# Second cross attention of a fused decoder: three products, one copy and the residual in another order

## The diff under test

Four places move. The copy of the values goes from ahead of the normalisation on ScalarE to behind the copy of the turned, normalised rows. The maxima product number 3 (the heads of group 2) is now made and copied behind the last turned pair of group 1, and that pair stands ahead of the score step 13; the order of the banks follows. The maxima product number 4 (group 3) goes ahead of the last turned pair of group 2. The residual, four products of 128 columns with the identity, goes behind the last two steps of sums, and four clock products follow it in place of six.

```diff
--- before.py
+++ after.py
@@ -319,7 +319,7 @@
             return g + 2
 
         SLOTS = [("m", 0)] + [("t", u) for u in range(4)] + [("m", 1)] + [("t", u) for u in range(4, 8)]
-        SLOTS += [("m", 2)] + [("t", u) for u in range(8, 14)] + [("m", 3)] + [("t", u) for u in range(14, 24)]
+        SLOTS += [("m", 2)] + [("t", u) for u in range(8, 16)] + [("m", 3)] + [("t", u) for u in range(16, 24)]
         LAST_BANKS = (0, 1, 3, 7, 4, 5, 2, 3)
 
         def slot_bank(kind, n):
@@ -1060,9 +1060,9 @@
             e_turned(1, 2)
             e_scores(12)
             e_weigh(1, 0)
+            e_turned(1, 3)
             e_scores(13)
             e_maxima(3)
-            e_turned(1, 3)
             e_scores(14)
             e_weigh(1, 1)
             e_turned(2, 0)
@@ -1072,8 +1072,8 @@
             e_weigh(1, 3)
             e_turned(2, 2)
             e_weigh(2, 0)
+            e_maxima(4)
             e_turned(2, 3)
-            e_maxima(4)
             e_weigh(2, 1)
             e_turned(3, 0)
             e_turned(3, 1)
@@ -1083,12 +1083,12 @@
             e_turned(3, 3)
             e_weigh(3, 0)
             e_weigh(3, 1)
+            e_weigh(3, 2)
+            e_weigh(3, 3)
             pe.wait_ge(S["bias_xb"], nth(BIASED, "e"))
             for i in range(NT):
                 mm(pb(i, 0, D), ident, XB[:, i * D:(i + 1) * D], last=False)
-            e_weigh(3, 2)
-            e_weigh(3, 3)
-            keep_clock(5, 6)
+            keep_clock(5, 4)
             pe.wait_ge(S["e_otc"], 1)
             for k in range(2):
                 mm(pb(4 + k, 0, N), W1E[:, k * D:(k + 1) * D], OET[:, :]).then_inc(S["e_h"], 1)
@@ -1317,13 +1317,13 @@
             A(PTD[:, N:2 * N], pb(1, 0, N), ACT.Copy).then_inc(S["d_ptc_act"], 1)
 
 
+            normalise("e")
+            act.wait_ge(S["norm_xt"], nth(LAYERS, "e"))
+            A(XF[:, 0:P], pb(7, 0, P), ACT.Copy).then_inc(S["e_xf"], 1)
             act.wait_ge(S["e_constants"], 2)
             act.wait_ge(S["e_v"], 1)
             A(VE[:, :].rearrange("p (m c) -> p m c", c=BY)[:, :, 0:EY], pb(1).rearrange("p (m c) -> p m c", c=EY),
               ACT.Copy).then_inc(S["e_vc"], 1)
-            normalise("e")
-            act.wait_ge(S["norm_xt"], nth(LAYERS, "e"))
-            A(XF[:, 0:P], pb(7, 0, P), ACT.Copy).then_inc(S["e_xf"], 1)
             act.wait_ge(S["e_kprep"], 1)
             for g in range(GY):
                 act.wait_ge(S["e_q"], g + 1)
@@ -1351,8 +1351,6 @@
                 for n in range(2 * JY if g < GY - 1 else JY):
                     if g == 0 and n % JY == 0:
                         e_with_maxima(n // JY)
-                    if g == 1 and n == 6:
-                        e_with_maxima(3)
                     u = 2 * JY * g + n
                     k, j = turned_part(u)
                     act.wait_ge(S["e_st"], u + 1)
@@ -1360,8 +1358,8 @@
                         act.wait_ge(S["e_u"], MT * (g - 1) + 2 * (k + 1))
                     A(PTE[k][:, 2 * j * N:(2 * j + 2) * N], pb(slot_bank("t", u)), ACT.Exp,
                       scale=1.0 / math.sqrt(EY)).then_inc(S["e_exp"], 1)
-                if g == 0:
-                    e_with_maxima(2)
+                if g < 2:
+                    e_with_maxima(g + 2)
             act.wait_ge(S["e_u"], MT * (GY - 1))
             probs = PTE[1][:, :].rearrange("p (j q n) -> p j q n", q=2, n=N)
             for q in range(2):
```

## The program it belongs to

```python
# L1_xattn: 16 heads of width 8, 256 image rows, 512 text rows
q = (x @ Wq + bq).reshape(B, N, 16, 8)
k = (y @ Wk + bk).reshape(B, M, 16, 8)
v = (y @ Wv + bv).reshape(B, M, 16, 8)
scores = einsum('bnhd,bmhd->bhnm', q, k) / sqrt(8)
attn = softmax(scores, axis=-1)
out = einsum('bhnm,bmhd->bnhd', attn, v).reshape(B, N, 128)
x = x + relu(out @ W1 + b1) @ W2 + b2
```

## The kernel as it stood

| | before |
|---|---|
| time, median of three runs | 170.08 us |
| the profiled execution | 170.18 us |
| its span, slowest core (3) | 168.4 us |
| spans of the eight cores | 166.4 to 168.4 us |
| granted TensorE clock, every core | 1.000 |
| TensorE busy | 155.4 us (92%) |
| VectorE busy | 107.5 us (64%) |
| ScalarE busy | 100.2 us (60%) |
| GpSimd busy | 80.6 us (48%) |
| maxima of the scores on VectorE (L1829) | 16 of 1218 ns, 18.6 us |
| exponentials on ScalarE (L1361) | 28 of 596 ns, 15.1 us |

### One profiled run, no edit

One profiled execution on the slowest core, in us unless ns is written; L12 is line 12 of the kernel. 1 busy time (PEld: TensorE's weight loads), 2 busy tenths in 40 slices (PEclk: granted clock), 3 DMA queues, 4 the chain that ended last, 5 costly groups with the idle time before them and its releaser, 6 DMA issues.

```text
span 168.4 us, 3337 instructions; the slowest of 8 cores (166.4 to 168.4 us)
## 1 busy us (share of the span) xinstructions
PE 155.4 (92%) x1179; PEld 110.7 (66%) x1179; DVE 107.5 (64%) x297; ACT 100.2 (60%) x244; POOL 80.6 (48%) x158
## 2 busy tenths in 40 slices
PE   6798998999999898999999989899999999999991
PEld 2384766777765645749999656544544545799991
DVE  2545867766714389478964754499897433775574
ACT  3356686666942429387984644677668853554430
POOL 2403629986895628826920111268847502053240
PEclk9999999999999999999999999999999999999999
DMA  4549999729500000000000070000000000000001
GB/s 113 106 49 192 380 292 320 323 71 332 194 17 4 0 0 0 4 0 0 0 4 4 2 263 0 0 4 0 0 4 0 0 4 0 0 4 2 0 0 31
DMA packets 3427, 11.44 MB, mean 68 GB/s; under 512 B 370, under 2 KB 1651, under 8 KB 2644
## 3 DMA queue, kind: packets, MB, share of 16 engines
q1 hardware_dynamic: 3412, 11.24, 22.1%
HBM read 11.11 MB, written 0.13 MB: 67 GB/s over the span
## 4 chain that ended last, share of the span: by engine, by line
PE 65%; ACT 12%; DVE 8%; DMA 7%; issue 4%; POOL 1%; SPq 1%; DVEq 0%; ACTq 0%
PE PS L250 61%; ACT a_probs L1139 4%; DMA a_wqk<-in_wqk 3%; DMA a_wv<-in_wv 3%; ACT b_probs L1223 2%; DVE a_negmax L1465 2%; DVE a_qk_low L1433 2%; PE PS L625 2%; ACT a_qk_high L1132 1%; PE PS L565 1%; POOL a_probs L463 1%; ACT e_probsT L1361 1%; ACT a_probsT L1147 1%; DVE pack_start L1648 1%; ACT a_outT L1151 1%
## 5 line engine op out<-in xcount | busy, mean ns | idle before, releaser
L250 PE MATMUL PS<-ones_for_clock 128*128 128x512 bf16 x76 | 21.6, 413 | 1.3 <-POOL ones_for_clock L447 1.3
L424 POOL TENSOR_TENSOR rstd<-bn_mean_var,minus_half 128x1 f32<-128x1 f32 (+2 forms) x8 | 5.3, 672 | 31.9 <-DVE bn_mean_var L1396 19.6
L1139 ACT ACTIVATE a_probs<-PS,a_negmax 128x256 f32<-128x256 f32 x32 | 14.8, 474 | 7.9 <-DVE a_negmax L1465 7.9
L1829 DVE TENSOR_REDUCE e_max<-PS 128x2 f32<-128x1024 f32 x16 | 18.6, 1218 | 1.0 <-PE PS L250 0.9
L1648 DVE SCALAR_TENSOR_TENSOR pack_start<-PS,router,pack_start 128x128 f32<-128x128 f32 x50 | 14.3, 344 | 4.9 <-PE PS L250 4.7
L1361 ACT ACTIVATE e_probsT<-PS 128x512 f32<-128x512 f32 x28 | 15.1, 596 | 3.7 <-PE PS L250 3.7
L463 POOL TENSOR_SCALAR a_probs<-a_probs,a_recip 128x256 f32<-128x256 f32 x32 | 14.8, 481 | 4.3 <-DVE a_recip L1477 4.3
L250 PEld LDWEIGHTS PS<-ones_for_clock 128*128 128x128 bf16 x76 | 7.4, 104 | 10.8 <-issue 4.5
L549 POOL TENSOR_TENSOR hidden<-silu,up 128x256 f32<-128x256 f32 x9 | 6.6, 735 | 14.2 <-ACT silu L1278 14.2
L442 POOL TENSOR_TENSOR c_w_low<-c_w,c_w_high 128x256 fp32r<-128x256 f32 x16 | 11.6, 727 | 1.3
L1278 ACT ACTIVATE silu<-PS 128x512 f32<-128x512 f32 (+1 forms) x17 | 9.9, 581 | 3.9 <-PE PS L250 3.9
(11 more groups left out here) (258 smaller groups left out, 422.1 us busy)
## 6 DMA issues: line engine op xcount, KB each, us to landing
c_w<-in_w SPq DMA_DIRECT2D x2, 1024.0 KB, 13.7
pack_fw<-in_fw SPq DMA_DIRECT2D x1, 1104.0 KB, 12.0
f_gate<-in_fg SPq DMA_DIRECT2D x1, 1088.0 KB, 13.5
f_up<-in_fu SPq DMA_DIRECT2D x1, 1088.0 KB, 6.1
pack_cw<-in_cw SPq DMA_DIRECT2D x1, 1028.0 KB, 17.4
pack_ew<-in_ew SPq DMA_DIRECT2D x1, 838.0 KB
pack_aw<-in_aw SPq DMA_DIRECT2D x1, 768.0 KB, 10.4
a_wv<-in_wv SPq DMA_DIRECT2D x2, 256.0 KB, 5.5
```

The costliest lines, as they stand in the source:

```text
L250: return mm_(o, l, r, start=first, stop=last)
L1139: last = A(PA[h % 4][:, i * N:(i + 1) * N], pb(h % 3, i * N, (i + 1) * N), ACT.Exp, bias=NMXA[:, 2 * h + i:2 * h + i + 1], accum_out=SUMA[ ...
L1829: V.tensor_reduce(ME[g % 2][:, i * JY:(i + 1) * JY].rearrange("p (h a) -> p h a", a=2)[:, :, a:a + 1], PS[:, w % 2 * 1024:(w % 2 + 1) * 10 ...
```

## On the chip

The kernel needs nearly the same time, 0.35% less.

The changed kernel took 169.34 us, the median of 20 runs, against 170.03 us for the kernel before in 20 runs on the same chip: a ratio of 0.9965, with a 95% interval from 0.9948 to 0.9982. That is 0.69 us by the medians, 0.60 us by the ratio, and 0.3 to 0.9 us by the interval (0.0018 and 0.0052 of 170.03 us). Ratios here leave out the slow runs, in which the cores of one die show a lower clock (one of the kernel before took 188.48 us), so they differ a little from the quotient of the two medians.

A forecast was written before the change was run, and what follows sets the result against it. Bound: TensorE's order, VectorE's maxima and, from 132.86 us, ScalarE's gapless exponentials; the wait ending last counts. Terms 0.1 + 0.4 + 0.15 = 0.65 us, from 170.08 to 169.4 us; range 168.8 to 170.1 us.

The forecast's parts named there:

- the sum of 0.65 us: Whole second cross attention layer: predicted gains of 0.1, 0.4 and 0.15 us added up, taking the kernel from 170.08 to 169.4 us.
- The value copy off the norm's path: ScalarE at the layer's normalisation: copy moved behind the norm leaves the path; 0.1 us, as the second half awaits GpSimd's root.
- The last turned pair of group 1 fills the hole: TensorE ahead of score step 13: the pair, about 0.5 us, fills idle time; step 14 and group 2's first pair 0.3 us sooner.
- The maxima product of group 3 (product 4) holds back a turned pair: TensorE from 131.24 us: that pair's exponentials come about 0.5 us later, taken up by ScalarE's 0.45 us idle before 132.86 us.
- Both together: Moves of the two maxima products: the exponentials of group 3 come about 0.4 us earlier.
- The last step of sums ends 0.15 us sooner: Layer's end: without the residual ahead, the second of the last two sums steps ends about 0.15 us sooner.
- Against it: Strongest opposite case: turned pair waits for its bank, residual and clock products end late; 0.6 us later, 170.7 us; no separate chance.
- The chance of 0.58: Whole kernel: chance given to a time within 0.5%, against 0.34 for faster and 0.08 for slower by over 0.5%.

## Review

### Why the prediction was right

The prediction, 169.4 us, was within 0.1 us of the measured 169.34 us. Part of that closeness is luck, as the gain in time is known only to 0.3 to 0.9 us; the better measure is the sum of 0.65 us, of which the layer shows 0.54 us. The main cause of the measured outcome is that work which needs nothing late was put where TensorE waited, and work that late results need was put in front. The largest part is maxima product 4 ahead of the last turned pair of group 2: by itself it ends the layer 0.22 us earlier. Beside it stand the residual behind the last sums (0.15 us alone), maxima product 3 behind the last turned pair of group 1 (0.11 us alone) and the value copy (0.09 us alone). Together they take 0.54 us off a layer that has 37.37 us from its zero, the start of its second variance, to the statistics of its result.

- *The value copy off the norm's path gives 0.1 us, not 0.5 us.* Right: 0.08 us at ScalarE's copy of the turned rows, 0.09 us at the end of the layer. The norm's first half starts 0.25 us earlier, but its second half waits 0.19 us for GpSimd's root.
- *The last turned pair of group 1 fills the hole ahead of score step 13, and step 14 and the first turned pair of group 2 start 0.3 us sooner.* This is the term that was mis-sized. TensorE's hole is filled, but with this part alone step 14 comes 0.16 us and the pair 0.11 us sooner, and ScalarE's idle time of 1.14 us only moves behind the copy of product 3, where it is 1.21 us. Step 14 takes over the banks of step 12 and so waits for VectorE's maximum of them, which had not moved; that wait, hidden before behind TensorE's own work, ended last. It was readable: the maximum ends near 125.80 us and the score step started at 126.10 us. With a step of sums put into that wait TensorE went on 0.18 us sooner, which shows the wait.
- *The maxima product of group 3 (product 4) holds back a turned pair by as much as it takes, 0.5 us, and ScalarE's 0.45 us of idle time takes this up.* The mechanism was right. The hold was 0.30 us, not 0.5 us, as TensorE had been waiting for a bank there, so this part gave 0.22 us, more than the 0.1 us left for it in the sum. The row of exponentials that now has no gap gains a little too: two of 0.60 us one behind the other take 1.09 us. The Trainium skill, page "ScalarE: Activation LUTs", section "What ACT_TABLE_LOAD costs", has consecutive activations overlap by about 93 ns; the trace agrees, with 2 x 0.60 - 1.09 = 0.11 us.
- *Both together give 0.4 us.* 0.30 us were measured: the last exponential ends 0.39 us earlier, 0.09 us of it from the value copy. The two errors had opposite signs, but did not cancel in full.
- *The last step of sums ends 0.15 us sooner without the residual ahead.* Right: 0.15 us at the start of VectorE's turning, beyond the 0.39 us of the exponentials, and 0.15 us with this part alone. TensorE's four residual and four clock products end 0.01 us behind VectorE's turning, and cost nothing.
- *Against it: the turned pair waits for its bank and holds the maxima back, and the residual ends too late.* Neither came: score step 13 starts 20.60 us behind the layer's zero after and 20.68 us before, and its maximum also comes 0.08 us sooner, not later; the first product with W1 follows VectorE's first step on the last sums by 1.48 us before and after, so the clock products hold nothing up.

That 0.54 us in the layer are also 0.54 us in the kernel follows from what stands behind it: the experts start from this result, and 0.53 us are left at the end of the span. The chance of 0.58 for a change within 0.5% was the case that came (0.35% by the ratio).

### What to carry to other kernels

Before counting a hole as gained, follow the next instruction on the same engine to each of its waits: the one that was hidden behind the engine's own work becomes the last, and its distance (here 0.16 us, not the 0.4 us of the hole) is the most that can be gained. Here the product whose result opened the next group paid ahead of a pair whose consumer still had work queued, and it cost that consumer less than its length (0.30 of 0.49 us), as the engine had been waiting for a bank. Idle time that vanishes in front of one instruction has to be looked for in front of the next. Where changes are worth 0.1 us in 170 us, count from a fixed event inside the stage: that scatters by 0.06 us, while run times scatter by more than 1 us.

### What the runs showed of the hardware that was not expected

The work of this layer repeats within 0.06 us over eight cores and seven kernels wherever the order of instructions is the same, although its start scatters by 2 us from core to core. The granted TensorE clock, 1.000 of its upper level (2.4 GHz) on every core of the execution before, was 0.996 to 0.998 on three cores of the one after. It did not come from the two clock products that were left out: other executions of the kernel before show 0.996 to 0.998 on some cores too, and the kernel with the value copy moved alone keeps all of them and shows 0.996 to 0.999 on six cores. Nor did it touch the layer: on core 4 after (0.997) the windows of the trace show 1.00 from 100 to 160 us and 0.95 in the last 8 us, in which TensorE is busy for 4.67 us, and the layer ends 36.83 us behind the zero, as on cores at 1.000.

The order of two steps on TensorE can be worth 0.1 us with no wait changed: scores directly ahead of a turned pair, both on 64 rows, take 0.90 us with the sums ahead of them, and 1.00 us when the sums stand between them. What makes the difference was not tried.
